# Three hardware loops of a hybrid layer kernel written out in full

## The diff under test

The three helpers no longer build a hardware loop. They call the body for every index with constant numbers, so that each wait has a constant count, each DMA a fixed address, and no stream a branch back. The bodies are untouched.

```diff
@@ project
         def rounds(eng, body):
-            for u in range(4):
-                body(u, u // 2, u % 2, (True, u > 0, u > 1), nu - 1 - u)
-            if nb > 3:
-                with eng.Fori(2, nb - 1) as b:
-                    for c in range(NC):
-                        body(b * NC + c, b, c, (True, True, True), 2)
-            for u in range(nu - 2, nu + 2):
-                body(u, u // 2, u % 2, (u < nu, u <= nu, True), nu - 1 - u)
+            for u in range(nu + 2):
+                body(u, u // 2, u % 2, (u < nu, 0 < u <= nu, u > 1), nu - 1 - u)
@@ attend
-            for n in range(-2, NSL):
-                at(n)
-            if LOOPS > 1:
-                with eng.Fori(1, LOOPS) as it:
-                    for j in range(NSL):
-                        body(it * NSL + j, j, lambda k, j=j: it + (j + k) // NSL, {d: True for d in (-1, 0, 1, 2)})
-            for n in range(max(NSL * LOOPS, NSL), npairs + 1):
+            for n in range(-2, npairs + 1):
                 at(n)
@@ finish
-            for u in range(min(4, nu - 4)):
-                at(u)
-            if nb > 4:
-                with eng.Fori(1, nb // 2 - 1) as it:
-                    for k in range(4):
-                        body(it * 4 + k, it * 2 + k // 2, k % 2, k, lambda d, k=k: it + (k + d) // 4, 4)
-            for u in range(nu - 4, nu):
+            for u in range(nu):
                 at(u)
```

More of the change, by code:

```diff
@@ L784, in attend @@
     npairs = nb * NPR
-    LOOPS = (npairs - 2) // NSL
     with ExitStack() as ctx:
```

## The computation

```python
def recurrence(x):                       # W_in, W_gx, W_ga, W_out: 256 x 256
    x = x @ W_in + b_in
    gate_x, gate_a = sigmoid(x @ W_gx + b_gx), sigmoid(x @ W_ga + b_ga)
    log_a = -8.0 * gate_a * softplus(a_param)
    a, scale = exp(log_a), sqrt(1.0 - exp(2.0 * log_a))
    # h[t] = a[t] * h[t-1] + scale[t] * (gate_x * x)[t]
    return h @ W_out + b_out

def attention(x):                        # 16 heads of 16 features, window w = 128
    q, k, v = heads(x @ Wqkv.T + bqkv)
    rp = einsum('bhik,rk->bhir', q, Wr) + br          # 257 relative positions
    pos[i, j] = rp[i, clip(j - i, -w, w) + w]
    return softmax(q @ k.T / 4 + pos) @ v

def ffn(x):                              # x_prev: the token before
    r = sigmoid((mu_r * x + (1 - mu_r) * x_prev) @ W_r.T)
    k = (mu_k * x + (1 - mu_k) * x_prev) @ W_k.T
    return r * (square(relu(k)) @ W_v.T)

x = x + recurrence(layernorm(x)); x = x + ffn(layernorm(x))
x = x + attention(layernorm(x));  x = x + ffn(layernorm(x))
```

## Where the time went without the edit

| what | value |
|---|---|
| median of three runs | 7624.15 us |
| profiled execution, its own time | 7632.41 us |
| span of its profile | 7630.6 us |
| instructions in the profile | 144443 |
| TensorE matmul, busy | 6240.2 us (82%) |
| VectorE, busy | 4889.8 us (64%) |
| GpSimd, busy | 4524.7 us (59%) |
| ScalarE, busy | 3929.7 us (51%) |
| mean granted TensorE clock | 0.883 |

### Its profile

One profiled execution on the slowest core, in us unless ns is written; L12 is line 12 of the kernel. 1 busy time (PEld: TensorE's weight loads), 2 busy tenths in 40 slices (PEclk: granted clock), 3 DMA queues, 4 the chain that ended last, 5 costly groups with the idle time before them and its releaser, 6 DMA issues. The chain is left out here.

```text
span 7630.6 us, 144443 instructions
## 1 busy us (share of the span) xinstructions
PE 6240.2 (82%) x46464; PEld 2837.3 (37%) x46464; DVE 4889.8 (64%) x8075; ACT 3929.7 (51%) x5618; POOL 4524.7 (59%) x4754
## 2 busy tenths in 40 slices
PE   5787787688888888888888888888888888888566
PEld 3444444333333333333333333333333333333344
DVE  6888888655555555555555555555555555555999
ACT  4555555355555555555555555555555555555333
POOL 3444444366666666666666666666666666665677
PEclk9999999788898988898888888898989888899788
DMA  1222222365565555556555555555555555554322
GB/s 48 83 67 76 76 67 84 97 177 172 167 172 170 168 169 170 172 169 173 170 167 170 172 162 173 166 171 169 168 171 171 170 169 171 168 171 135 99 94 77
DMA packets 835400, 1099.20 MB, mean 144 GB/s; under 512 B 69936, under 2 KB 780660, under 8 KB 834932
## 3 DMA queue, kind: packets, MB, share of 16 engines
q1 hardware_dynamic: 834932, 1091.77, 48.7%
HBM read 568.20 MB, written 523.23 MB: 143 GB/s over the span
## 5 line engine op out<-in xcount | busy, mean ns | idle before, releaser
L1068 DVE TENSOR_REDUCE at_mx_sb<-at_mx 128x1 f32<-128x512 f32 x4096 | 2629.0, 685 | 1921.1 <-PE at_mx L1148 1309.4
L999 ACT ACTIVATE at_p<-at_st 128x1024 f32<-128x1024 f32 x2048 | 2096.6, 1024 | 1456.0 <-PE at_st L1112 1447.3
L976 POOL TENSOR_TENSOR at_pos<-at_win,at_one 128x384 f16<-128x384 f32 x2048 | 1694.4, 827 | 1874.3 <-DMA at_win<-scr_tab 1874.3
L978 POOL TENSOR_TENSOR at_pos<-at_win,at_pos 128x384 f16<-128x384 f32 x2048 | 1871.1, 914 | 160.7
L1134 PE MATMUL at_mx<-at_k,at_q 55*128 55x512 f16 (+3 forms) x5376 | 1404.4, 354 | 385.6 <-DVE at_mx_sb L1068 263.5
L994 ACT ACTIVATE at_tab<-at_tab_bank 128x384 f32<-128x384 f32 x2048 | 1006.7, 492 | 1126.1 <-PE at_tab_bank L1159 1070.2
L1182 PE MATMUL at_o<-at_p,at_v 128*32 128x512 f32 x8192 | 1285.5, 716 | 0.3 <-ACT at_p L999 0.3
L1159 PE MATMUL at_tab_bank<-at_wt,at_q 51*128 51x384 f16 x2048 | 713.5, 348 | 331.4 <-DVE at_q L1044 232.8
L1100 PE MATMUL at_st<-at_q,at_k 55*128 55x512 f16 (+3 forms) x5376 | 891.0, 353 | 81.3 <-issue 81.3
L1112 PE MATMUL at_st<-at_ident_h,at_pos 128*128 128x128 f16 x11264 | 938.2, 234 | 0.0
L1112 PEld LDWEIGHTS at_st<-at_ident_h,at_pos 128*128 128x128 f16 x11264 | 782.8, 105 | 228.8 <-issue 120.5
(11 more groups left out here) (179 smaller groups left out, 6355.1 us busy)
## 6 DMA issues: line engine op xcount, KB each, us to landing
scr_tab<-at_tab SPq DMA_DIRECT2D x1024, 384.0 KB, 4.3
at_win<-scr_tab SPq DMA_DIRECT2D x1024, 384.0 KB, 3.7
at_k<-scr_k SPq DMA_DIRECT2D x768, 64.0 KB, 2.6
scr_v<-pj_vp SPq DMA_DIRECT2D x32, 1024.0 KB, 5.3
at_v<-scr_v SPq DMA_DIRECT2D x128, 256.0 KB, 2.7
pj_xl<-in_x SPq DMA_DIRECT2D x32, 512.0 KB, 6.0
scr_x<-pj_xb SPq DMA_DIRECT2D x32, 512.0 KB, 3.1
at_q<-scr_q SPq DMA_DIRECT2D x256, 64.0 KB
```

Of the source, the lines that this page charges most:

```text
L976: pool.tensor_tensor(part[:, 0:TW], src[:], one[:].to_broadcast([P, TW]), ALU.mult).then_inc(tab_hi, 1)
L978: pool.tensor_tensor(part[:, LO:WW], src[:], part[:, 0:TW], ALU.subtract).then_inc(tab_lo, 1)
L999: act.activation(pt[s % PTS][:], st[s % 2][:], ACT.Exp).then_inc(exp_done, 1)
L1068: dve.tensor_reduce(mx[i // NT][:, kh, col:col + 1], mx_bank[hh][:], AX_X, ALU.max, negate=True)\
```

## Forecast, written ahead of the run

The prediction took TensorE to bound the attention stage, most of the run, and VectorE the first stage. From 7624 us it took 176 for branches and 20 for the rest, added 25 for the clock: 7453 us, range 7370 to 7540.

## Timing with the edit

New time over old: 0.9658, so faster.

The written-out kernel takes 7361.35 us in the median of four runs (7360.94 to 7369.03), against 7622.48 us for the kernel before (four runs): a ratio of 0.9658, 95% interval 0.9641 to 0.9675. The profiled execution has a span of 7359.8 us, with a mean granted TensorE clock of 0.897 (0.883 before).

The account below looks back on a forecast made before the run.

Parts of the forecast that it names:

- TensorE sets the pace of attention, and its branch is on the path: Attention stage: TensorE, busy 513.5 of 600 us, sets the pace; its waits fit one per branch, 4.4 us each.
- 176 us of idle time at the branches: Attention stage: TensorE's first score and first maxima products wait 81.3 and 95.2 us over 40 branches; about 176 us can go.
- 25 us taken off the gain for a falling clock: Granted clock, 0.89 in the attention stretch, may sink when TensorE idles less; 25 us added to the time.
- 20 us for the other stages and for register work: First and last stages, where branches should cost little, plus register work: 20 us gained together.
- The feared end, instruction fetch that starves an engine in straight code: Fetch, 7.19 MB before, grows and starves an engine at new places, giving about 7680 us; a slower end had chance 0.05.

## Review

### Why the forecast was right in kind and too small

The forecast was 7453 us, in a range of 7370 to 7540: 176 us gained at TensorE's branches in the attention stage and 20 us elsewhere, 25 us lost to a lower clock. The kernel took 7361.35 us.

**The main cause.** TensorE's loop body in the attention stage, three pairs of heads and 1752 matmuls and weight loads, was not kept from one iteration to the next, so after each of the 40 branches back its beginning had to be fetched anew, and TensorE ran out of instructions: pairs with a branch took 48.0 us, the others 41.0 us, which is also what a pair takes written out. Four measurements carry this. With TensorE's attention stream alone written out the kernel took 7371.6 us against 7632.5 us; with the four other streams written out and TensorE looped, 7622.8 us. At ten branches of the kernel before, three packets of TensorE's instructions came within 12 us, against five in 84 us between branches. With the body cut to 1224 instructions, by leaving out the products that add the position term to the scores, the looped kernel fetched 33 packets of TensorE's instructions instead of 439 and had no such wait at its branches. Straight code is fetched as well, 320 packets with TensorE's attention stream written out, but without such a wait: it is the fetch behind a branch that comes late.

The Trainium skill, page "Advanced Engine Details and Errata", section "ISA Cache", gives TensorE 128 KB for instructions, in lines of 16 KB or 256 instructions, and adds "Only 2 cache lines!". The packets agree with the line: 7.19 MB / 439 is 16.4 thousand bytes, or 16 times 1024. By an estimate from the 128 KB the long body takes about 7 of 8 lines, 1752 / 256, and would be kept; the run shows that it was not. By two lines the short body, about 5 lines, would not be kept either; the run shows that it was. The measurements decide. Where the bound lies between 1224 and 1752 instructions wasn't tried. One possible reason, not shown, is that the loop needs room for more than its body: at some 259 instructions in a packet (87 packets fewer for 22528 instructions left out of straight code) the long body is about 7 packets, but the trace before has 10 in an iteration, between 3102.0 and 3231.5 us; by an estimate from that the short body would need about 5 + 3 = 8.

**TensorE sets the pace of attention, and its branch is on the path: right.** Writing out the other streams brought about 10 us. Alone, TensorE's brought 261 of the 285 us that writing out the whole stage brought.

**176 us of idle time at the branches: right.** TensorE's two waits for nothing that the profile shows, 40 times each, vanished, and TensorE's idle time in the stage fell by 169.2 us, from 781.4 to 612.2 us.

**25 us taken off the gain for a falling clock: the step that failed.** The forecast held that the clock might sink when TensorE idled less. It rose, from 0.89 to 0.92 in the attention stage, and the same matmuls were busy for 114.5 us less. The trace before had it: at the ends of pairs that were looked at, the clock falls to 1.2 GHz behind a wait for VectorE, and around a branch it read 0.68, 0.50, 0.50, 0.62 in four consecutive windows of 4 us, against a single window at 0.59 where there was no branch. A branch cost 4.4 us of waiting and between 2.6 (by the pair times, 48.0 - 41.0 - 4.4) and 2.9 us (114.5 / 40) of matmul time lost to the lower clock. With the term at +114.5 instead of -25, the forecast gain for the attention stage would have been 176 + 114.5 = 290 us; the trace shows 283.7.

**20 us for the other stages and for register work: wrong.** The first stage grew by 15.3 us and the last lost 2.4 us, 33 us off in the other direction, which hid part of the clock's error. Register counts cost next to nothing: in the loop, the pairs without a branch were as fast as written out, and a kernel with TensorE's counts still from registers, but 19 branches instead of 40, was 199 us faster. TensorE's view of waits before has no wait on issue outside attention, so its branches in the first stage had cost nothing visible; written out, its granted clock read 0.87 instead of 0.89 and its matmuls were busy for 38 us more. With the attention stage alone written out, the first stage ended at 1603.9 us instead of 1618.5 us, and the kernel took 7347.0 us. Why its clock is lower when written out is open.

**The feared end, instruction fetch that starves an engine in straight code: did not come.** No wait on issue stands among TensorE's waits after, and TensorE's queue, q8, fetched less, 6.05 MB instead of 7.19, while that of the other engines grew from 0.24 to 1.78 MB:

```profile
q8 instruction: 369, 6.05, 0.3%
q14 instruction: 217, 1.78, 0.1%
```

Fetching was the trouble of the loop: it fetched its long body anew in each iteration and, compared with the kernel in which TensorE's attention stream alone was written out, (439 - 320) / 40 = 3 packets more for each branch.

### What to carry to other kernels

Look at the first instructions of a loop's body for waits that the profile puts down to no other engine ("issue"), one per iteration, and at the packets of the engine's instruction queue: if they grow with the iterations, the body is not kept, and each branch can starve the engine. Then write that one engine's stream out, or make the body short enough to be kept; with TensorE's attention body cut from 1752 to 1224 instructions the loop was 56 us faster than straight code, so writing out is no gain in itself. Price such a gap with the clock behind it: here 4.4 us of waiting cost 7.

### What the runs showed that was not expected

A loop whose body is kept can beat the same stream written out: 7246.1 against 7302.0 us for TensorE's attention stream without the position products, with no wait on issue in either, and the granted clock of the stage at 0.86 against 0.85. The first stage, with the same sign, took 1603.9 us looped and 1618.5 us written out. In both, straight code ran the same matmuls at a lower mean clock; the cause was not found.
